# Table rows of 225 columns that end in a one, a moments pass in place over blocks of 1280 rows, and a later Wo product

## The edit

Table rows get a 225th column that is one. The moments pass drops the separate tile H0: it works in place in the loaded table rows, in blocks of 1280 rows with 10 rows a partition and five buffers. The variance is put together from the two halves that bn_stats leaves (no bn_aggr), and eps and the division by D move into ScalarE's square root. In the second edge stage the products of the edge rows and their sums become one product with 97 columns, and TensorE does the Wo product after the sums of the next group. The last stage keeps blocks of 640 rows but reads them in the order of rows that the moments pass used.

```diff
@@ -80,6 +80,7 @@
     assert N <= 1 << 16 and 2 * TQ <= 256
     assert NT >= N and E < EP and TILES % 2 == 0
     YW = D + DE
+    RW = YW + 1
 
     BR = 5
...
     x1_slot = nc.dram_tensor("x1_by_slot", [EP + P, D], f32).ap()
-    ye_tab = nc.dram_tensor("y_e_by_node", [NT, YW], f32).ap()
+    ye_tab = nc.dram_tensor("y_e_by_node", [NT, RW], f32).ap()
 
     def bc(a, p, n):
...
-        fill_ye = fills.enter_context(nc.sbuf_tensor("fill_ye", [P, FILL_R, YW], f32))
+        fill_ye = fills.enter_context(nc.sbuf_tensor("fill_ye", [P, FILL_R, RW], f32))
         b_parts = [fills.enter_context(nc.sbuf_tensor(f"b_parts{k}", [1, 3, D], bf16)) for k in range(2)]
         b_spread = sem("biases_spread")
...
@@ -292,6 +293,7 @@
                     pool.memset(pad_dst[:, :], N)
                     pool.memset(pad_front[:, :], -1).then_inc(pads_ok, 1)
                     pool.memset(fill_ye[:, :, D:YW], 0.0)
+                    pool.memset(fill_ye[:, :, YW:RW], 1.0)
                     pool.memset(tile_dst[:, :, :], 0)
                     pool.memset(tile_nxt[:, :, :], 1)
...
-            ye = tb("ye", [P, TG, YW])
+            ye = tb("ye", [P, TG, RW])
             em = tb("em", [P, TG, DE])
             psA, psE, psZ, psT, psX, psY = (ps(name)[0] for name in ("psA", "psE", "psZ", "psT", "psX", "psY"))
...
                         at = TG * DE
                         for j in range(TG):
-                            pe.matmul(psT[0:DE, at:at + DE], em[b][:, j, :], ye[b][:, j, D:YW],
-                                      start=(j == 0), stop=(j == TG - 1))
-                        for j in range(TG):
-                            last = pe.matmul(psT[0:DE, at + DE:at + DE + 1], em[b][:, j, :], ones[:, :],
+                            last = pe.matmul(psT[0:DE, at:at + DE + 1], em[b][:, j, :], ye[b][:, j, D:RW],
                                              start=(j == 0), stop=(j == TG - 1))
                         last.then_inc(gram_done, 1)
 
@@ -1031,13 +1030,14 @@
 
                     def body(t):
                         staged(GROUPS, turn, t, -2)
-                        staged(GROUPS, outp, t, -2)
                         product(*t)
                         staged(GROUPS, sums, t, 1)
+                        staged(GROUPS, outp, t, -2)
                         staged(GROUPS, gram, t, -1)
                         edges(*t)
                         staged(GROUPS, lambda *m: look_up(pe, *m), t, LEAD)
                     sums(*unit(0))
+                    pe.wait_ge(primed, 1)
                     pipeline(pe, GROUPS, body, peel=2)
                     gram(*unit(GROUPS - 1))
                     for n in range(GROUPS - 2, GROUPS):
@@ -1104,6 +1104,8 @@
                 def _(dve):
                     dve.memset(aT[NB - 1][:, GE - 1:GE], 0.0)
                     dve.memset(e_gram[:, :], 0.0)
+                    for b in range(NB):
+                        dve.memset(ye[b][:, :, YW:RW], 1.0)
                     dve.memset(eT[NB - 1][:, GE - 1:GE], 0.0).then_inc(primed, 1)
                     dve.wait_ge(primed, 1)
 
...
 
 
-        FW = YW + 1
 
         def size(n):
 
             return (REST, 1) if isinstance(n, int) and n == BLOCKS else (P, BR)
 
-        def rows_of(t, n, c):
+        def rows_of(t, n, b, c):
 
             pr, rr = size(n)
-            return t[bass.ds(n * BLK, pr * rr), 0:c].rearrange("(p r) c -> p r c", r=rr)
-
-
-        gx = sb("gx", [P, FW])
+            if rr == 1:
+                return t[n * BLK:n * BLK + pr, 0:c].rearrange("(p r) c -> p r c", r=1)
+            half = b % 2
+            return t[bass.ds((n - half) * BLK, 2 * BLK), 0:c].rearrange("(p h r) c -> h p r c", h=2, r=BR)[half]
+
+        CR = 2 * BR
+        CBLOCKS = BLOCKS // 2
+        CUNITS = CBLOCKS + 1
+        assert BLOCKS % 2 == 0 and NB % 2 == 0
+
+        def pair_size(n):
+
+            return (REST, 1) if isinstance(n, int) and n == CBLOCKS else (P, CR)
+
+        def pair_rows(t, n, c):
+
+            pr, rr = pair_size(n)
+            return t[bass.ds(n * CR * P, pr * rr), 0:c].rearrange("(p r) c -> p r c", r=rr)
+
+
+        gx = sb("gx", [P, RW])
         ge = sb("ge", [DE, DE + 1])
...
         with ExitStack() as st:
             def tb(name, shape, dt=f32):
                 return [st.enter_context(nc.sbuf_tensor(f"{name}_c{b}", shape, dt)) for b in range(CB)]
 
             def t1(name, shape):
                 return st.enter_context(nc.sbuf_tensor(name, shape, f32))
-            xb = tb("xb", [P, BR, D])
-            F = tb("F", [P, BR, YW])
-            H0 = tb("H0", [P, BR, FW])
-            st6 = tb("st6", [P, BR, 6])
-            mv = tb("mv", [P, BR, 2])
-            var = tb("var", [P, BR])
+            xb = tb("xb", [P, CR, D])
+            F = tb("F", [P, CR, RW])
+            st6 = tb("st6", [P, CR, 6])
+            apart = tb("apart", [P, CR])
+            both = tb("both", [P, CR])
+            spread = tb("spread", [P, CR])
+            var = tb("var", [P, CR])
+            eps_col = t1("eps_col", [P, 1])
             psG = st.enter_context(nc.psum_tensor("psG", [P, 512], f32))
             blk_in = sems("c_block_loaded", CB)
-            e_done = sem("c_edge_part_copied")
-            ones_set = sem("c_ones_set")
+            eps_set = sem("c_eps_set")
             s_done = sem("c_sum_ready")
+            stats_done = sem("c_halves_ready")
             small = sem("c_small_steps")
             std_done = sem("c_std_ready")
             r1_done = sem("c_rstd_ready")
             r_done = sem("c_rstd_and_shift_ready")
             n_done = sem("c_h0_ready")
             m_done = sem("c_moments_added")
+
             with nc.Block() as block:
                 @block.sync
                 def _(sp):
                     def load(n, b, f):
-                        pr, rr = size(n)
+                        pr, rr = pair_size(n)
                         wait(sp, s_done, n - CB + 1)
-                        wait(sp, e_done, n - CB + 1)
                         hold(sp)
-                        sp.dma_start(xb[b][0:pr, 0:rr, :], rows_of(x, n, D)).then_inc(blk_in[b], 16)
-                        sp.dma_start(F[b][0:pr, 0:rr, :], rows_of(ye_tab, n, YW)).then_inc(blk_in[b], 16)
-                    pipeline(sp, UNITS, lambda t: load(*t), CB)
+                        sp.dma_start(xb[b][0:pr, 0:rr, :], pair_rows(x, n, D)).then_inc(blk_in[b], 16)
+                        wait(sp, m_done, n - CB + 1)
+                        hold(sp)
+                        sp.dma_start(F[b][0:pr, 0:rr, :], pair_rows(ye_tab, n, RW)).then_inc(blk_in[b], 16)
+                    pipeline(sp, CUNITS, lambda t: load(*t), CB)
 
                 @block.vector
                 def _(dve):
-                    for b in range(CB):
-                        last = dve.memset(H0[b][:, :, YW:FW], 1.0)
-                    last.then_inc(ones_set, 1)
+                    dve.memset(eps_col[:, :], EPS).then_inc(eps_set, 1)
 
                     def add(n, b, f):
-                        pr, rr = size(n)
+                        pr, rr = pair_size(n)
                         dve.wait_ge(blk_in[b], 32 * f)
-                        wait(dve, m_done, n - CB + 1)
-                        dve.scalar_tensor_tensor(H0[b][0:pr, 0:rr, 0:D], xb[b][0:pr, 0:rr, :], 2.0,
-                                                 F[b][0:pr, 0:rr, 0:D], ALU.mult, ALU.add).then_inc(s_done, 1)
+                        y = F[b][0:pr, 0:rr, 0:D]
+                        dve.scalar_tensor_tensor(y, xb[b][0:pr, 0:rr, :], 2.0, y, ALU.mult, ALU.add
+                                                 ).then_inc(s_done, 1)
 
                     def stats(n, b, f):
-                        pr, rr = size(n)
+                        pr, rr = pair_size(n)
                         dve.wait_ge(s_done, n + 1)
                         hold(dve)
                         for j in range(rr):
-                            last = dve.bn_stats(st6[b][0:pr, j, :], H0[b][0:pr, j, 0:D])
-                        last.then_inc(small, 1)
-
-                    def moments(n, b, f):
-                        pr, rr = size(n)
-                        dve.wait_ge(small, 3 * n + 1)
-                        hold(dve)
-                        for j in range(rr):
-                            last = dve.bn_aggr(mv[b][0:pr, j, :], st6[b][0:pr, j, :])
-                        last.then_inc(small, 1)
-
-                    def variance(n, b, f):
-                        pr, rr = size(n)
-                        dve.wait_ge(small, 3 * n + 2)
-                        dve.tensor_scalar(var[b][0:pr, 0:rr], mv[b][0:pr, 0:rr, 1], EPS, None,
+                            last = dve.bn_stats(st6[b][0:pr, j, :], F[b][0:pr, j, 0:D])
+                        last.then_inc(stats_done, 1)
+
+                    def halves(n, b, f):
+                        pr, rr = pair_size(n)
+                        dve.wait_ge(stats_done, n + 1)
```

(103 more changed lines are left out.)

## The program it belongs to

```python
# layer 0, called with x0 = x
x_t = scatter_mean(x0 @ W1 + b1, src, dst)
x1 = relu(layer_norm(x_t, g1, be1))
x_t = scatter_mean(x1 @ W2 + b2, src, dst)
x2 = relu(layer_norm(x1 + x_t, g2, be2))
y = x2 @ Wo + bo + x0
h0 = layernorm(x + y)
# layer 1
e = segment_sum(edge_attr, dst) / max(count, 1)
h = concat([h0, e, u[0] for every node]) @ W1 + b1
mu, var = mean(h, axis=0), mean((h - mean(h, axis=0)) ** 2, axis=0)   # over all nodes
h = relu((h - mu) * rsqrt(var + eps) * gamma + beta)
out = layernorm(h0 + h @ W2 + b2)
```

## Where the time went without the edit

| what | value |
|---|---|
| median of 3 runs | 1687.3 us (1683.73 to 1694.85) |
| the profiled execution's own time, and its span | 1676.21 us, 1674.1 us |
| TensorE / VectorE / ScalarE / GpSimd busy over the span | 83% / 76% / 67% / 42% |
| granted TensorE clock, mean of the span | 0.929 |
| one gather on GpSimd (L507, xg_b), mean | 958 ns, 196 of them |
| one output product of the last stage (L1534), mean and count | 279 ns, 1564 |

### One profiled run, no edit

How to read it: one execution, slowest core, us unless ns; L and a number is a source line. 1 busy time by engine, 2 the same in 40 slices (tenths; PEclk the granted TensorE clock), 3 DMA queues, 4 the chain that set the end, 5 groups by cost and what they waited for, 6 DMA issues and landing times. The chain is left out here.

```text
span 1674.1 us, 37733 instructions
## 1 busy us (share of the span) xinstructions
PE 1395.7 (83%) x9169; PEld 1230.2 (73%) x9169; DVE 1266.5 (76%) x4825; ACT 1114.2 (67%) x3112; POOL 704.2 (42%) x687
## 2 busy tenths in 40 slices
PE   1788887668888788888846888869999999999998
PEld 0555565457766676677745766759999999999998
DVE  4677776546567756757738999939999999999997
ACT  0344443646666756757637999917888888888887
POOL 2777776067677767767750000002222222222221
PEclk9999999997889958969967999969999999999999
DMA  2788888254444434434319999734444444444441
GB/s 63 251 286 306 300 300 287 63 142 127 123 130 131 131 102 128 135 119 130 109 51 380 345 348 348 263 128 172 175 177 177 176 176 176 176 176 176 176 177 60
DMA packets 185176, 309.58 MB, mean 185 GB/s; under 512 B 48236, under 2 KB 116708, under 8 KB 182162
## 3 DMA queue, kind: packets, MB, share of 16 engines
q1 hardware_dynamic: 150508, 239.02, 41.8%
q0 software_dynamic: 21952, 43.39, 8.7%
q10 hardware_dynamic: 12666, 26.61, 4.1%
HBM read 207.79 MB, written 106.16 MB: 188 GB/s over the span
## 5 line engine op out<-in xcount | busy, mean ns | idle before, releaser
L1492 POOL TENSOR_TENSOR hb_d<-F_d,c_bc 128x640 f32<-128x640 f32 (+1 forms) x79 | 121.4, 1537 | 664.4 <-DVE F_d L1606 664.4
L507 POOL DMA_INDIRECT xg_b<-x_by_slot,idx_b x196 | 187.7, 958 | 134.1 <-ACT idx_b L499 67.4
L507 POOL DMA_INDIRECT xg_a<-in_x,idx_a x196 | 195.5, 997 | 72.5 <-issue 56.1
L519 POOL DMA_INDIRECT y_e_by_node<-ye_b,pidx_b x196 | 195.5, 997 | 65.9 <-issue 63.8
L1552 ACT ACTIVATE aH_d<-psH_d,bn_shift,bn_scale 128x320 f32<-128x320 f32 x314 | 182.4, 614 | 60.9 <-ACT o_d L1575 36.8
L1336 PE MATMUL psG<-H_c 128*128 128x225 f32 (+1 forms) x782 | 171.2, 366 | 57.3 <-ACT H_c L1307 57.3
L1336 PEld LDWEIGHTS psG<-H_c 128*128 128x128 f32 (+1 forms) x782 | 143.9, 192 | 84.6 <-ACT H_c L1307 55.2
L1534 PE MATMUL psO_d<-v,aH_d 128*128 128x128 f32 x1564 | 193.7, 279 | 1.1 <-ACT aH_d L1552 1.1
L1534 PEld LDWEIGHTS psO_d<-v,aH_d 128*128 128x128 f32 x1564 | 189.0, 191 | 1.6 <-issue 1.2
L1575 ACT ACTIVATE o_d<-v_d,nmr_d,r_d 128x128 f32<-128x128 f32 x391 | 159.3, 482 | 40.9 <-DVE nmr_d L1648 40.9
L1307 ACT ACTIVATE H_c<-H_c,h_s,h_r 128x128 f32<-128x128 f32 x391 | 158.5, 481 | 0.0
(11 more groups left out here) (221 smaller groups left out, 3879.3 us busy)
## 6 DMA issues: line engine op xcount, KB each, us to landing
y_e_by_node<-fill_ye SPq DMA_DIRECT2D x23, 1904.0 KB
F_c<-y_e_by_node SPq DMA_DIRECT2D x78, 560.0 KB, 4.9
F_d<-y_e_by_node SPq DMA_DIRECT2D x78, 560.0 KB, 4.0
xb_c<-in_x SPq DMA_DIRECT2D x78, 320.0 KB, 3.7
xb_d<-in_x SPq DMA_DIRECT2D x78, 320.0 KB, 2.8
out<-o_d ACTq DMA_DIRECT2D x78, 320.0 KB, 2.2
x_by_slot<-x_a SPq DMA_DIRECT2D x49, 256.0 KB, 5.6
x1r_b<-x_by_slot SPq DMA_DIRECT2D x49, 256.0 KB
```

What stands on the lines that cost most here:

```text
L507: pool.indirect_dma_start(rows[b][:, j, :], None, table, bass.IndirectOffsetOnAxis(ap=idx[b][:, j:j + 1], axis=0)).then_inc(gat[b], 16)
L519: pool.indirect_dma_start(table, bass.IndirectOffsetOnAxis(ap=idx[b][:, j:j + 1], axis=0), rows[b][:, j, :], None, bounds_check=top, oob_i ...
L1492: pool.tensor_tensor(hb[b][0:pr, 0:rr, :], F[b][0:pr, 0:rr, 0:D], bc(c2_bc[0:pr, :], pr, rr), ALU.add).then_inc(hb_done, 1)
```

## Forecast, written ahead of the run

The prediction took GpSimd to pace the edge stage (3 us saved) and transfers to bound the moments pass (net 11 us saved), with the last stage unchanged: 1687 - 3 - 11 = 1673 us, between 1655 and 1687.

## Timing with the edit

Change in run time: +4.2%.

The changed kernel takes 1756.34 us in the median (1753.74 to 1762.61), against 1685.51 us of the kernel before in the same session: 4.2% slower, ratio 1.0417 with a 95% interval of 1.0365 to 1.0469. The profiled execution took 1762.61 us, with a span of 1760.8 us. In some executions the kernel before is slower at a lower granted clock; every ratio in this text leaves those runs out, the medians do not.

What follows compares the result with a forecast made beforehand.

Steps and rivals of the forecast that it cites:

- The stage is paced there, so the TensorE savings become idle time.: Edge stage: GpSimd's scatters and gathers fill the 10.2 us group, so TensorE's saving of about 2.5 us a group gains nothing.
- Only the last groups can shorten: 3 us: End of the edge stage: only the last groups, with no gathers left, get shorter, saving 3 us.
- 190 us against about 205 us now: Moments pass over all nodes: with lighter ScalarE and VectorE, transfers bound it at 190 us, 15 us less than now.
- net 11 us: Moments pass: 15 us saved, less 3 to 4 us because first and last blocks are twice as large.
- the two bounds that the prediction took: Moments pass: transferring x and table takes 200 us at 353 GB/s or 179 us at 396 GB/s.
- The rival that the prediction named: Moments pass: held buffers or 900-byte rows cost 0.9 us more per block, kernel 1704 us; chance of slower 0.08.

## Review

### Why the prediction was wrong

The forecast was 1673 us, 0.8% faster; the kernel took 1756.34 us against 1685.51 us, 4.2% slower.

**The main cause.** In the second edge stage TensorE now does the Wo product (x2 times Wo) after the product with the layer's weights and the sums of later groups. VectorE waits for the Wo product, to add the bias and put y into the table row, before it goes on to the step (v, which takes the product out of PSUM) that TensorE's next product waits for. So the two engines wait for each other once a group, in a closed ring, and TensorE does its part of the ring at its low clock. The stage grew from 537.2 to 623.2 us. With that one line put back the kernel took 1680.47 us (ratio 0.9961, 0.9914 to 1.0009); with that line alone moved in the kernel before it took 1774.07 us; with the line left late but VectorE's row part of y taken one group later, it took 1650.17 us (ratio 0.978, 0.9702 to 0.9858). Ratios are to the kernel before, and the run with the line alone is a single one.

**The failed step: "The stage is paced there, so the TensorE savings become idle time."** The step put the price of moving the Wo product at nothing, because GpSimd was taken to pace the stage. GpSimd's eight indirect transfers of 1.28 us a group are indeed a floor, about 10.2 us, and the eight passes that TensorE saved did not show: with the Wo product early and all the other changes in, the stage took 545.4 us, no less than before. But the argument from a saturated engine only bounds a gain. It says nothing on what a reordering can cost, and the prediction treated the moved product purely as a wait removed. Its wait did go (59.3 us to 0.0 between 500 and 850 us). What was not asked is who reads the result that now comes later: VectorE waited 42.3 us for it in that stretch before, so it already had no slack, and it waited 140.0 us after.

**The sum that was missing** could have been made from the timeline of the kernel before. From a row part of y to the end of the next v (649.74 to 656.37 us) VectorE works 5.7 us when its 0.97 us of waiting is left out; TensorE's product and sums took 3.1 us at a granted clock of 1.00 (649.43 to 652.56), the Wo product 1.2 us (648.44 to 649.6); with two hand-overs of 0.15 us, as the later traces show them, the ring is about 10.3 us. That is an estimate; with TensorE kept busy by useless products one turn measured 10.46 us. It is already above GpSimd's 10.2 us, so by the prediction's own reckoning the move had nothing to win, and with the 7.4 us that TensorE's part took at the low clock it had some 3 us a group to lose.

**The clock makes the ring as long as it is.** In the ring as built TensorE waits twice a group, up to 2.7 and 1.5 us, and its granted clock averages 0.69 to 0.77 over the stretches from 500 to 800 us, against 0.79 to 0.86 before; in a cycle read from its timeline the product, the sums and the Wo product ran at 0.50 to 0.54, that is almost wholly at 1.2 GHz. With eight useless products a group put into those waits the clock rose to 0.90 to 0.97, TensorE's part of the ring fell from 7.4 to 4.6 us, the stage from 623.2 to 548.2 us and the kernel to 1684.61 us, in one run. So 75 us of the stage came back with the clock. That clock is above the one of the kernel before, so this is not the clock's share of the 86 us; the share at an equal clock was not measured. And the clock costs this much only inside the ring: with the row part of y taken a group later TensorE waited as long for v (39.3 against 39.0 us over 500 to 800 us), its clock was 0.83 to 0.84, and the stage was the fastest of all. The Trainium skill, "TensorE: Matmul & The Clock Gate", section "What's actually happening", says that the gate grants the half or the full rate by how busy TensorE has been recently; the trace agrees, with 1.00 in the 4 us before the 2.1 us wait and 0.50 behind it.

**"Only the last groups can shorten: 3 us" was too small a gain.** GpSimd did not keep its pace throughout in the kernel before (69.25 and 71.28 us busy in two of three stretches of 100 us, where 76.3 is full). With the late Wo product and VectorE's row part of y one group later the stage fell to 513.3 us, 24 us less than before and 32 us less than with the Wo product early. So there was more to win than 3 us. Whether the late Wo product or the later row part brings it is not shown: no run had the later row part with the Wo product early. The prediction took GpSimd's pauses from the row of the scatters, which holds issue alone (40.9 of 41.8 us); the row of the gathers in the same 350 us has 15.5 us of waiting for indices from ScalarE.

**The moments pass: "190 us against about 205 us now", net 11 us.** Measured: 210.5 us against 210.9 us from first add to scaling; the time before was itself put 6 us too low. The lighter engines came about as forecast (VectorE and ScalarE each fell to about 80 us in 100), and the transfers stayed at 349 GB/s, the slow end of the two bounds that the prediction took (353 and 396 GB/s), where it took the middle. At 349 GB/s the 70.6 MB are 202 us. The term that was missing is, by the timeline, a second ring: ScalarE now takes the square root of a block behind the normalisation of the one before, and with blocks of 1280 rows this chain is 4.98 us a block, 194 us in all. With 22% fewer bytes read the new pass still took 206.1 us, against 208.4 us with all of them. Transfers and this chain are nearly equal limits, so neither lighter engines nor fewer bytes could show; no run took the chain away, so its share is argued. The old pass was not held by transfers: with 22% fewer bytes it took 209.4 us against 210.9 us, with ScalarE busy 157.54 of 160 us.

**The rival that the prediction named** (rows of 900 bytes and held buffers making the moments pass 20 us longer, 1704 us) did not happen either: a scatter took 999 ns against 998 ns, and the pass kept its length. (Its sum is also slightly off: 40 blocks at 0.9 us are 36 us, which against the net 11 us won makes 25 us longer, not 20.) The kernel came out on the slow side for a reason that was not among those weighed.

### What to carry to other kernels

Before an in-order engine's work is moved behind other work, follow the result of the moved instruction to its reader and on round to the instruction that the engine itself waits for, and add up that ring from measured rows, once at TensorE's full clock and once at its low one; a saturated third engine caps the gain of a move, never its cost. If a product must come later, let its reader come a group later as well: here that turned a loss of 4.2% into a gain of 2.2% (1.4 to 3.0%). A square root or another small step that the next block hangs on should be tried ahead of the long work on its engine; here the timeline suggests it, and no run tested it.

### What the runs showed of the hardware

Useless work on TensorE made the kernel faster by 72 us, in one run: eight 128x128 fp32 products a group raised the granted clock over 500 to 800 us from between 0.69 and 0.77 to between 0.90 and 0.97. The clock fell to its lower level in a loop whose longest wait for TensorE between 500 and 850 us was 2.7 us. Table rows of 900 bytes cost the scatters nothing (999 ns against 998 ns for rows of 896 bytes), and the reads of the moments pass ran at about the same rate (349 against 353 GB/s).
